# 192-wide contractions of a vision block as 128-row and 64-row passes, and a new order of the work around them

### What does this kernel compute?

```python
h = concat([patches @ conv_w + conv_b + pos, txt], axis=1)
# mixing block, on _ln(h):
k, v, sr = h @ Wk_a.T, h @ Wv_a.T, sigmoid(h @ Wr_a.T)          # 192 -> 192 each
y = bi_wkv(decay / T, first / T, k, v)                           # scan forwards and backwards over tokens
x = x + sr * y @ Wo_a.T
h = _ln(x, ln2_w, ln2_b)
kf = square(relu(h @ Wk_f.T))                                    # 192 -> 768
x = x + sigmoid(h @ Wr_f.T) * (kf @ Wv_f.T)                      # 192 -> 192, 768 -> 192
# feed-forward layer, on _layernorm(h):
out = new_gelu(x @ W0.T + b0) @ W1.T + b1                        # 192 -> 768 -> 192
# then quantized attention, then the experts
```

### Which lines change?

The channels of a group now lie on partitions as a block of 128 and, with an overlap, a block of 128 that begins at channel 64. Each contraction over 192 becomes one pass of 128 rows and one of 64, with the 64 rows in the upper or the lower half of the array by turns; passes of one height stand together in chains. The weights are loaded in pieces to fit. The feed-forward's contraction moves ahead of mixing's transposes on TensorE; on VectorE its norm moves ahead of the key scan, and its end ahead of the scans that sum; ScalarE and GpSimd follow.

```diff
+        def rest(odd):
+            return slice(0, 64) if odd else slice(64, P)
+        def wide(w, odd):
+            return w[:, 0:HID].rearrange("p (k e n) -> p k e n", e=2, n=P)[:, :, odd, :]
+        def narrow(w, odd):
+            return w[rest(odd), HID:HID + HID // 2].rearrange("p (k n) -> p k n", n=P)
...
+                def split(dst, src, ready):
+                    def columns(odd):
+                        return src.rearrange("p c (k e n) -> p c k e n", e=2, n=P)[:, :, :, odd, :]
+                    load(wide(dst, 0)[0:HC], columns(0)[:, 0], ready)
+                    load(wide(dst, 0)[HC:P], columns(0)[0:P - HC, 1], ready)
+                    load(wide(dst, 1)[0:P - HC], columns(1)[64:HC, 0], ready)
+                    load(wide(dst, 1)[P - HC:P], columns(1)[:, 1], ready)
+                    load(narrow(dst, 0), columns(0)[P - HC:HC, 1], ready)
+                    load(narrow(dst, 1), columns(1)[0:64, 0], ready)
...
-                load(lnv[:, :, :], a["ln"], "kvr_w")
-                load(wkvr[:, :, :, :], a["w_kvr"], "kvr_w")
+                for dst, src in ((lnr[0:HC, 0], a["ln"]), (lnr[HC:P, 0], a["ln"][0:P - HC]),
+                                 (lnr[0:P - HC, 1], a["ln"][64:HC]), (lnr[P - HC:P, 1], a["ln"])):
+                    load(dst, src, "ln_in")
+                for dst, src in ((wkvr[0:HC, 0:3:2, :], a["w_kvr"][:, 0, 0:3:2, :]),
+                                 (wkvr[HC:P, 0:3:2, :], a["w_kvr"][0:P - HC, 1, 0:3:2, :]),
+                                 (wkvr[0:P - HC, 1, :], a["w_kvr"][64:HC, 0, 1, :]),
+                                 (wkvr[P - HC:P, 1, :], a["w_kvr"][:, 1, 1, :]),
+                                 (wkvr[64:P, 3:5, :], a["w_kvr"][P - HC:HC, 1, 0:3:2, :]),
+                                 (wkvr[0:64, 3, :], a["w_kvr"][0:64, 0, 1, :])):
+                    load(dst, src, "kvr_w")
...
+                    if 0 <= i and i + 2 < NG:
+                        first_inverses(i + 2)
                     if i + 1 < NG:
                         gp.wait_ge(s["ex"], g + 1)
                         gp.wait_ge(s["b_scan"], g + 1)
                                          ).then_inc(s["dpart"], 1)
                         gp.tensor_tensor(out=D1[:, 1, :, :], in0=EX[:, 1, :, :], in1=bb, op=ALU.mult
                                          ).then_inc(s["dpart"], 1)
-                    if 0 <= i and i + 2 < NG:
-                        first_inverses(i + 2)
...
-                            mm = pe.transpose(dst[0:HC, c, j * P:(j + 1) * P], src[:, j, c * HC:(c + 1) * HC],
-                                              ident[:, :])
+                            mm = pe.transpose(dst[:, c, j * P:(j + 1) * P], src[:, j, c * 64:c * 64 + P], ident[:, :])
                     mm.then_inc(s[turned], 1)
+                def third(bank, w, x, k, done):
+                    for m in range(3 * k, 3 * k + 3):
+                        pe.matmul(bank(m), w[:, m * P:(m + 1) * P], x[:, m % 2, :],
+                                  start=True, stop=False, skip_group_check=True)
+                    for m in range(3 * k, 3 * k + 3):
+                        r = rest(m % 2)
+                        pe.matmul(bank(m), w[r, HID + m // 2 * P:HID + (m // 2 + 1) * P], x[r, 1 - m % 2, :],
+                                  start=False, stop=True, skip_group_check=True).then_inc(s[done], 1)
...
-                def part(w, ps):
-                    r = rows(ps)
-                    for c in range(2):
-                        pe.matmul(r[:, 0:GB, 0:T], wkvr[:, c, w, 0:P], hT[:, c, :], start=c == 0, stop=c == 1)
-                    for half in range(2):
-                        tok = slice(half * GT // 2, (half + 1) * GT // 2)
-                        for c in range(2):
-                            mm = pe.matmul(r[64 * half:64 * half + 64, GB:ROWS, 0:T], wkvr[:, c, w, P:C],
-                                           hT[:, c, tok], start=c == 0, stop=c == 1)
-                    mm.then_inc(s["kvr"], 1)
...
-                    part(0, slot(K_SLOT))
-                    if g >= 2:
                         pe.wait_ge(s["gate"], g - 1)
-                    part(1, slot(V_SLOT))
-                    part(2, slot(R_SLOT))
+                    def up(w):
+                        return rows(slot((K_SLOT, V_SLOT, R_SLOT)[w]))[:, 0:GB, 0:T]
+                    def low(w, half):
+                        return rows(slot((K_SLOT, V_SLOT, R_SLOT)[w]))[64 * half:64 * half + 64, GB:ROWS, 0:T]
+                    def tokens(half):
+                        return slice(half * GT // 2, (half + 1) * GT // 2)
+                    for w in range(3):
+                        pe.matmul(up(w), wkvr[:, w, 0:P], hT[:, w % 2, :], start=True, stop=False, skip_group_check=True)
+                    for w in range(3):
+                        r = rest(w % 2)
+                        pe.matmul(up(w), wkvr[r, 3 + w // 2, 0:P], hT[r, 1 - w % 2, :],
+                                  start=False, stop=True, skip_group_check=True)
+                    for w in range(3):
+                        for half in range(2):
+                            pe.matmul(low(w, half), wkvr[:, w, P:C], hT[:, w % 2, tokens(half)],
+                                      start=True, stop=False, skip_group_check=True)
+                    for w in range(3):
+                        r = rest(w % 2)
+                        for half in range(2):
+                            mm = pe.matmul(low(w, half), wkvr[r, 3 + w // 2, P:C], hT[r, 1 - w % 2, tokens(half)],
+                                           start=False, stop=True, skip_group_check=True)
+                        mm.then_inc(s["kvr"], 1)
...
                 def attention(g):
                     pe.wait_ge(s["y"], g * 2 + 2)
                     if g == 0:
-                        pe.wait_ge(s["mix_w"], 64)
-                    for j, (Y, r0, nr) in enumerate(((YP, 0, 8), (YX, 0, 4), (YX, 4, 4))):
-                        Y = Y[:, :, :]
-                        up = Y[:, r0:r0 + nr, :].rearrange("p r t -> p (r t)")
-                        low = Y[:, GB:ROWS, :].rearrange("p r t -> p (r t)")
-                        o = slot(ATTN)[:, j // 2, (j % 2) * 256:(j % 2) * 256 + C]
-                        pe.matmul(o, up, wo[:, 0, :], start=True, stop=False,
+                        pe.wait_ge(s["mix_w"], 16 * 9)
+                    def to(j):
+                        return slot(ATTN)[:, j // 2, (j % 2) * 256:(j % 2) * 256 + C]
+                    def flow(Y, r0, r1):
+                        return Y[:, r0:r1, :].rearrange("p r t -> p (r t)")
+                    for j, (Y, r0, r1) in enumerate(((YP, 0, 8), (YX, 0, 4), (YX, 4, 8))):
+                        pe.matmul(to(j), flow(Y, r0, r1), wo[:, 0, :], start=j != 1, stop=False, skip_group_check=True)
+                    for j in (1, 2):
+                        r = slice(64 * (j - 1), 64 * j)
+                        pe.matmul(to(j), flow(YX, GB, ROWS)[r, :], wo[r, 1, :], start=False, stop=True,
                                   skip_group_check=True)
-                        if j == 0:
-                            for q in (0, 64):
-                                mm = pe.matmul(o[q:q + 64, :], low[q:q + 64, :], wo[q:q + 64, 1, :],
-                                               start=False, stop=True, skip_group_check=True)
-                        else:
-                            q = 64 * (j - 1)
-                            mm = pe.matmul(o, low[q:q + 64, :], wo[q:q + 64, 1, :],
-                                           start=False, stop=True, skip_group_check=True)
+                    for r in (slice(0, 64), slice(64, P)):
+                        mm = pe.matmul(to(0)[r, :], flow(YP, GB, ROWS)[r, :], wo[r, 1, :], start=False, stop=True,
+                                       skip_group_check=True)
                     mm.then_inc(s["attn"], 1)
...
-                    for m in range(HCH):
-                        if g == EARLY and m == 4:
+                    for k in range(2):
+                        if g == EARLY and k == 1:
                             pe.wait_ge(s["h1"], NG)
-                        for c in range(2):
-                            mm = pe.matmul(slot(opened(g)[m // 2])[:, m % 2, 0:GT], w0[:, c, m * P:(m + 1) * P],
-                                           xf[:, c, :], start=c == 0, stop=c == 1)
-                        mm.then_inc(s["upf"], 1)
+                        third(lambda m: slot(opened(g)[m // 2])[:, m % 2, 0:GT], w0, xf, k, "upf")
...
                     if g == END:
                         pe.wait_ge(s["qk_in"], 4)
-                    for m in range(HCH):
-                        if g == END and m == 2:
-                            pe.wait_ge(s["xf"], EARLY * 2 + 2)
-                        for c in range(2):
-                            mm = pe.matmul(slot(UP[m // 2])[:, m % 2, 0:GT], wkf[:, c, m * P:(m + 1) * P],
-                                           hT2[:, c, :], start=c == 0, stop=c == 1)
```

(101 more changed lines are left out.)

### Where does the old version spend its time?

The page is one execution under the profiler, slowest core; times in us unless marked ns, Lnnn a source line. Parts: engine busy times, 40 slices in busy tenths (PEclk is TensorE's granted clock), DMA queues, the critical chain, the costliest instruction groups (busy, mean ns, idle before and its releaser), DMA issues. The chain is left out here.

```text
span 977.5 us, 14471 instructions
## 1 busy us (share of the span) xinstructions
PE 733.7 (75%) x5186; PEld 571.7 (58%) x5187; DVE 670.8 (69%) x1180; ACT 445.2 (46%) x758; POOL 295.5 (30%) x233
## 2 busy tenths in 40 slices
PE   4949999999999999999318206540392599999990
PEld 3426677767768667766216105420292499999980
DVE  6899989998988983154596999789809622222225
ACT  2424555656564534245426957772540132332323
POOL 2313324150413320000090850000200266666650
PEclk7568999999999999999755555555555599999995
DMA  7100000000000000000000000000290011112117
GB/s 221 44 24 1 25 1 24 1 25 1 25 1 1 1 1 1 1 1 0 1 1 2 1 1 1 2 1 0 50 312 2 21 59 61 60 61 64 54 38 290
DMA packets 17428, 36.13 MB, mean 37 GB/s; under 512 B 4831, under 2 KB 11751, under 8 KB 17248
## 3 DMA queue, kind: packets, MB, share of 16 engines
q1 hardware_dynamic: 12096, 25.31, 8.3%
q0 software_dynamic: 5280, 10.14, 3.6%
HBM read 25.99 MB, written 10.13 MB: 37 GB/s over the span
## 5 line engine op out<-in xcount | busy, mean ns | idle before, releaser
L2200 ACT ACTIVATE xT<-PS 128x256 f32<-128x256 f32 x55 | 21.1, 383 | 154.4 <-PE PS L2146 154.4
L399 POOL TENSOR_TENSOR rs<-vp,neghalf 128x3 f32<-128x3 f32 x16 | 19.4, 1210 | 205.3 <-DVE vp L883 198.2
L2249 DVE COPY yb<-PS 128x192 f32<-128x192 f32 x55 | 19.7, 358 | 88.9 <-PE PS L2173 88.9
L2173 PE MATMUL PS<-W,hT 128*128 x440 | 80.6, 326 | 0.0
L2129 POOL DMA_INDIRECT y_rows<-yb,rows_to x55 | 64.5, 1173 | 51.4 <-DVE yb L2249 37.4
L2173 PEld LDWEIGHTS PS<-W,hT 128*128 128x128 f32 x440 | 70.2, 190 | 0.1
L572 PE MATMUL PS<-hT,wkf 96*128 96x384 f32 x192 | 66.8, 507 | 1.3 <-ACT hT L764 1.3
L2123 POOL DMA_INDIRECT xb<-x_rows,rows_from x55 | 53.9, 981 | 40.8 <-POOLq L1800 24.4
L541 PE MATMUL PS<-xf,w 96*128 96x384 f32 x192 | 63.9, 489 | 0.0
L1266 PE MATMUL PS<-KMX,Qi 32*48 32x96 bf16 x768 | 17.0, 274 | 61.0 <-ACT LA L1357 25.1
L2239 DVE COPY Wb<-W 128x768 f32 x55 | 30.9, 562 | 42.4 <-issue 25.3
(11 more groups left out here) (347 smaller groups left out, 1846.7 us busy)
## 6 DMA issues: line engine op xcount, KB each, us to landing
yk<-y_rows SPq DMA_DIRECT2D x8, 576.0 KB, 7.6
W<-in_w SPq DMA_DIRECT2D x1, 3072.0 KB, 20.7
LA<-in_patches SPq DMA_DIRECT2D x7, 384.0 KB, 3.2
x_rows<-X SPq DMA_DIRECT2D x4, 576.0 KB, 19.0
out_dram<-H SPq DMA_DIRECT2D x4, 576.0 KB, 4.0
hc<-in_text SPq DMA_DIRECT2D x8, 192.0 KB, 2.4
W<-in_w SPq DMA_DIRECT2D x2, 768.0 KB, 9.9
W<-in_w SPq DMA_DIRECT2D x2, 512.0 KB, 13.7
```

Of the source, the lines that this page charges most:

```text
L2173: mm = pe.matmul(PS[:, 6 + par, 0:C], hT[:, par, m * P:(m + 1) * P], W2[:, bass.ds(e * 4 + m, 1), :].rearrange("p a n -> p (a n)"), start= ...
```

### How fast was the old version?

| | before |
|---|---|
| time, median of 3 runs | 977.58 us (977.53 to 978.31) |
| time of the profiled execution | 979.36 us, span 977.5 us |
| PE busy | 733.7 us (75%) |
| DVE busy | 670.8 us (69%) |
| ACT busy | 445.2 us (46%) |
| POOL busy | 295.5 us (30%) |
| L541, feed-forward up | 63.9 us busy, 192 passes |
| L572, mixing's up-projection | 66.8 us busy, 192 passes |
| L478, keys, values, receptance, first 128 channels | 45.0 us busy, 96 passes |
| L584, gate, 12 passes of one group | 2.11 us |
| PE busy from 80 to 130 us and from 330 to 380 us | 49.04 us and 47.61 us of 50 |
| PE and DVE busy from 470 to 520 us | 14.07 us and 41.24 us of 50 |

### What was expected?

TensorE was taken to bound the mixing block between about 80 and 470 us. Saving 22 to 25 us there, less some 3 us of VectorE waits and 1 to 2 us of loads, nets about 20: 958 us, range 946 to 972.

### Faster or slower?

Slower: a run takes 1.1% more time than it did.

| | before | after |
|---|---|---|
| time, median of 4 runs each | 977.56 us (977.15 to 978.31) | 987.32 us (984.26 to 991.31) |
| ratio, 95% interval | 1 | 1.0106 (1.0086 to 1.0126) |
| span of the profiled execution | 977.5 us | 985.4 us |
| PE / DVE busy | 733.7 / 670.8 us | 701.9 / 679.9 us |

What follows compares the result with a forecast made beforehand.

Steps and rivals of the forecast that it cites:

- TensorE's saving: Mixing block: paired 64-row passes on opposite row halves cost two instead of three; about 3.1 us a group, 22 to 25 in all.
- The rival that I named: Full-column passes on opposite halves don't run side by side; height changes add 1.7 us a group, near 990 us; slower 0.10.
- a period near 41 us, with some 3 us lost: Mixing block's groups: VectorE's two added waits mostly fit into a period near 41 us, with some 3 us lost.
- new waits on VectorE: VectorE's new order adds two: the norm's reciprocal from GpSimd, and the contraction's end before the scans; some 3 us lost.
- this wait for GpSimd: VectorE waits for the norm's reciprocal from GpSimd; expected mostly to fit into the period near 41 us.
- the 1 to 2 us I had forecast for loads and copies: Kernel start: about twenty more loads and small copies cost 1 to 2 us.
- 39 us a group: VectorE in the mixing block: some 39 us of work per 44 us group.
- the 20 I forecast: Whole kernel: net gain of about 20 us, giving 958 us.
- the 0.19 us of the forecast: TensorE: each change between 128-row and 64-row passes costs about 0.19 us.

### Why was the prediction wrong?

**TensorE's saving: right in mechanism and size.** I forecast that pairs of 64-row passes on opposite halves run side by side and that this saves 3.1 us of TensorE per group of eight samples. Measured were 3.2: TensorE's work in a group fell from 43.3 to 40.2 us, three such contractions taking 1.48 us instead of 2.0. The Trainium skill says in "TensorE: Matmul & The Clock Gate", Part 3, that small contractions in distinct row groups run concurrently; the trace agrees. The rival that I named, passes that don't run side by side, did not happen, though the time came out close to the 990 us that I gave for it: that is chance.

**The step that failed: that this saving would shorten the group to "a period near 41 us, with some 3 us lost".** I looked for new waits on VectorE, and took TensorE's queue to stay full. What the change lost, it lost on TensorE itself, in round trips through ScalarE. TensorE takes its passes in the order of its loop, and three times a group it now stands for a result of ScalarE that had been covered by other TensorE work:

- 1.32 us before mixing's up-projection: the feed-forward's contraction used to lie between mixing's transposes and that projection; moved ahead of both, it no longer covers ScalarE's copy of the transposes. The old passes in the new order have the same wait, the new passes in the old order have not.
- 1.65 us before the first transposes of the group after next: ScalarE now makes their norm behind twelve relus and squares.
- 1.05 us before the embedding: keys, values and receptance form one chain and end together, so the keys' buffer is emptied later. With the new passes in the old order this wait stays, and with the keys in a chain of their own it is gone.

Together 4.0 us against 3.2 us saved: the period rose from 43.4 to 44.2 us instead of falling to 41. **This is the main cause of the outcome.** With ScalarE's norm put back ahead of the relus, the wait of 1.65 us was gone, the period fell by 1.7 to 42.5 us and the time to 983.28 us. So TensorE's waits set the 44.2 us, and not VectorE's work.

**What else was lost.** About 4.3 us went in one group alone: GpSimd's next instruction started 6.8 us after its reduction over partitions, 4.4 us after its own input was ready, and VectorE now needs that instruction's result, a norm's reciprocal root, ahead of its key scan and not behind it, so it stood 5.4 us. TensorE stood 2.8 us for VectorE in turn and then ran at half clock for some 3 us. With the reduction moved one group later the kernel took 982.16 us instead of 987.32. I had counted this wait for GpSimd as one that mostly fits; it does so in the usual group (1.0 us) but not in this one. At the start 2.2 us were lost. That is near the 1 to 2 us I had forecast for loads and copies, but by chance: with the norm put back only 0.6 us are lost there, so 1.6 are the same wait for ScalarE. What the loads cost was not tried by itself. With both moves, norm and reduction, the kernel took 979.95 us, no faster than the kernel before (ratio 1.0023, 1.0002 to 1.0044), and in the profiled execution the pipeline of groups ended 0.4 us earlier than in the kernel before instead of 9.2 us later.

**Why the gain could not have been had by the passes alone.** With the new passes in the old order the kernel took 1002.07 us, slower than with the change. The old order has a loop: mixing's norm on VectorE, 23 us of TensorE up to the end of mixing's down-projection, 20 us of VectorE to the end of the next norm, 43 us in all, just the period, with no wait in it above 0.41 us. I read only TensorE's busy share (49.95 of 50 us) and did not see that this loop was as long as TensorE's work. The chain lengthens it, because VectorE's key scan waits for keys that come at the chain's end: 3.3 us against 0.4. With the keys in a chain of their own and the same old order, the kernel took 986.14 us. The old passes in the new order took 997.78 us. Order alone and passes in one chain alone are each worse than both together, and both together are worse than neither.

**VectorE: its floor was mis-sized.** I put its work at 39 us a group. It was 38.7 us before and is 40.2 after (1.7 to 1.9 more in the one group that scales the attention weights), mostly since two of its products now meet GpSimd's: they take 2.1 us longer, while a short norm instruction that met GpSimd's before takes 0.9 us less. With the norm moved, VectorE goes round in 41.8 us: 39.9 busy, 1.0 waiting for GpSimd, the rest short gaps between instructions. So even without any wait of TensorE, no more than 1.6 us a group was to be had in this order, by my estimate 10 to 13 us in all, against the 20 I forecast.

### What carries over to other kernels?

Where one engine is busy 100% of a stage, a loop through several engines may be just as long as its work; add up that loop before counting on a saving of busy time. For each piece of work that moves, ask what it was covering: a contraction between a transpose and its use hides the copy out of PSUM, and a scan between a variance and its reciprocal hides another engine's delay. Chaining passes by shape makes the first result of the chain as late as the last, so the one that others wait for should keep a chain of its own.

### What did the runs show of the hardware?

**The clock.** A short wait of TensorE can cost more than its length. In the versions with the new passes and the old order, after waits of 2.6 and 3.3 us the granted clock fell from 1.00 to 0.50 (2.4 to 1.2 GHz) for some 3 us, and the 36 passes behind took 7.2 and 7.5 us instead of 5.9. In the changed kernel it fell likewise after waits of 2.77 us (the group with the reduction) and 2.12 us (behind group 6); after the waits of 1.05 to 1.65 us in each group it stayed at 1.00.

**The passes.** A change between 128-row and 64-row passes of 384 columns costs somewhat less than the 0.19 us of the forecast: six records of 128 rows take 2.13 us against 6 x 0.334 = 2.00, six of 64 rows in pairs 1.48 against 4 x 0.334 = 1.34.

**VectorE and GpSimd.** In the changed kernel two products of VectorE take 1.68 and 1.86 us; before they took 0.74. VectorE after (first fence), the first of the two before (second) and GpSimd after (third):

```profile
266.71 1.68 DVE L1029 TENSOR_TENSOR LA<-LA 128x576 f32<-128x576 f32 x1
268.31 1.86 DVE L1030 TENSOR_TENSOR LA<-LA 128x576 f32<-128x576 f32 x1
```

```profile
255.64 0.74 DVE L976 TENSOR_TENSOR LA<-LA 128x576 f32<-128x576 f32 x1
```

```profile
264.32 3.46 POOL L468 TENSOR_TENSOR LA<-LA 128x576 f32<-128x576 f32 x1 [3.22 <-DVE LA L1016]
267.73 1.82 POOL L470 TENSOR_TENSOR LA<-LA 128x576 f32<-128x576 f32 x1
```

Each of VectorE's ends about 0.6 us after one of GpSimd's (268.39 behind 267.78, 270.17 behind 269.55), as if they took turns. In the kernel before, the first norm's moments lay between the scans and these products, and GpSimd's last product had ended at 255.56 us, just before they began. The Trainium skill says in "SBUF — State Buffer", section "SBUF: two separate sides", that the port pair which VectorE and GpSimd share is an exclusive lock held for a whole instruction; the rows fit that, though no run here took GpSimd's products away to test it.

**GpSimd's reduction.** Its record is 0.38 us long, yet the next instruction of GpSimd started 6.8 to 7.4 us after its end in all eight kernels. In the changed kernel that instruction's input was ready 2.4 us after the end; for the other 4.4 us the profile shows nothing that it waited for.
